# A DeepFM forward pass on one core: the last two batch blocks in another order, small sums on GpSimd, and wider matmuls in two more blocks

**Profile.** The page is one execution under the profiler, slowest core; times in us unless marked ns, Lnnn a source line. Parts: engine busy times, 40 slices in busy tenths (PEclk is TensorE's granted clock), DMA queues, the critical chain, the costliest instruction groups (busy, mean ns, idle before and its releaser), DMA issues.

```text
span 138.4 us, 7757 instructions
## 1 busy us (share of the span) xinstructions
PE 107.4 (78%) x3136; PEld 82.0 (59%) x3136; DVE 69.2 (50%) x378; ACT 16.0 (12%) x82; POOL 95.6 (69%) x105
## 2 busy tenths in 40 slices
PE   2035865998898989897859886977969864999983
PEld 1001114667484756686749764857758652999872
DVE  3311152218384657555646662826646551646672
ACT  0000510010103102110211012010211020111111
POOL 1777778777877777777877777777777787777200
PEclk9999999999999999999999999999999999599999
DMA  1799999111111111111111121111111121011100
GB/s 31 187 307 366 361 370 312 23 17 17 20 14 23 20 15 20 17 17 20 23 16 16 20 22 15 16 19 22 15 17 20 15 20 18 14 19 19 15 5 1
DMA packets 7206, 8.67 MB, mean 63 GB/s; under 512 B 2774, under 2 KB 5287, under 8 KB 7171
## 3 DMA queue, kind: packets, MB, share of 16 engines
q10 hardware_dynamic: 3047, 6.33, 13.4%
q0 software_dynamic: 3232, 1.71, 11.4%
q1 hardware_dynamic: 892, 0.15, 0.6%
HBM read 8.18 MB, written 0.00 MB: 59 GB/s over the span
## 4 chain that ended last, share of the span: by engine, by line
POOL 60%; issue 20%; PE 10%; DMA 4%; DVE 3%; ACT 0%; DVEq 0%
POOL quad_rows L222 55%; POOL pair_rows L222 6%; PE ps L393 5%; DMA quad_rows<-cyclic,row_id 3%; PE ps L418 3%; PE ps L432 1%; DMA first_slot<-first_slots 1%; DVE h_t L333 1%; DVE r L362 0%; DVE r L330 0%; DVE x_t L276 0%; DVE emb_sum L281 0%; PE ps_row L452 0%; ACT probs L493 0%; DVE h_t L353 0%
## 5 line engine op out<-in xcount | busy, mean ns | idle before, releaser
L222 POOL DMA_INDIRECT quad_rows<-cyclic,row_id x93 | 87.8, 944 | 28.4 <-issue 28.4
L393 PE MATMUL ps<-w_sb,x_t 128*32 128x128 f32 (+1 forms) x1120 | 40.3, 279 | 11.2 <-DVE x_t L276 10.8
L393 PEld LDWEIGHTS ps<-w_sb,x_t 128*32 128x32 f32 (+1 forms) x1120 | 30.0, 111 | 17.6 <-DVE x_t L276 16.8
L418 PE MATMUL ps<-w_sb,h_t 128*32 128x128 f32 x1024 | 33.9, 287 | 5.9 <-DVE h_t L333 3.2
L418 PEld LDWEIGHTS ps<-w_sb,h_t 128*32 128x32 f32 x1024 | 29.7, 116 | 10.8 <-issue 9.3
L384 PE MATMUL ps<-w_sb,x_t 128*32 128x256 f32 (+1 forms) x336 | 27.2, 446 | 10.4 <-DVE x_t L309 5.6
L276 DVE STREAM_TRANSPOSE x_t<-quad_rows 128x32 f32<-128x32 f32 x96 | 17.7, 199 | 24.1 <-DMA quad_rows<-cyclic,row_id 23.3
L384 PEld LDWEIGHTS ps<-w_sb,x_t 128*32 128x32 f32 (+1 forms) x336 | 10.5, 121 | 22.2 <-DMA w_sb<-w 9.3
L330 DVE TENSOR_SCALAR r<-ps 128x128 f32<-128x128 f32 (+1 forms) x34 | 8.9, 263 | 14.7 <-PE ps L384 7.8
L432 PE MATMUL ps<-w_sb,h_t 128*32 128x64 f32 x512 | 11.5, 227 | 0.3 <-DVE h_t L353 0.3
L222 POOL DMA_INDIRECT pair_rows<-cyclic,row_id x8 | 7.7, 959 | 4.9 <-DVE row_id L251 2.7
(11 more groups left out here) (40 smaller groups left out, 52.1 us busy)
## 6 DMA issues: line engine op xcount, KB each, us to landing
quad_rows<-table SPq DMA_DIRECT2D x288, 0.1 KB
w_sb<-w ACTq DMA_DIRECT2D x7, 512.0 KB, 9.3
w_sb<-w ACTq DMA_DIRECT2D x2, 1024.0 KB, 14.4
quad_rows<-table ACTq DMA_DIRECT2D x96, 0.1 KB
quad_rows<-cyclic,row_id POOLq DMA_INDIRECT x93, 3.1
w_sb<-w ACTq DMA_DIRECT2D x1, 312.0 KB
pair_rows<-cyclic,row_id POOLq DMA_INDIRECT x8, 3.3
spread<-spreads ACTq DMA_DIRECT2D x1, 128.0 KB, 11.0
```

Source lines behind the costliest of these rows:

```text
L222: pool.indirect_dma_start(out=dst, out_offset=None, in_=cyclic, in_offset=bass.IndirectOffsetOnAxis(ap=row_id[:, at:at + 1], axis=0),).the ...
L393: mm = nc.tensor.matmul(in_quarter(l0_halves(n)[half], j), x_t[0:rows_, k, cols[n]], quarter(w0_sb[0:rows_, k, :], j)[:, some], start=(i = ...
L418: mm = nc.tensor.matmul(in_quarter(l1_out, j), h1_t[:, n, c, :], quarter(w1_sb[:, c, :], j), start=False, stop=(c == M1 - 1), skip_group_c ...
```

**Starting point.**

| what | value |
|---|---|
| median of 3 runs | 139.9 us (139.71 to 142.28) |
| the profiled execution: its time, its span | 140.2 us, 138.4 us |
| busy: TensorE, VectorE, ScalarE, GpSimd | 107.4, 69.2, 16.0, 95.6 us |
| chain that ended last, by engine | POOL 60%, issue 20%, PE 10%, DMA 4%, DVE 3% |
| the two row-id operations on 14 columns ahead of the first gather (L248, L251) | 0.17 us each, begun at 2.53 and 2.74 |
| relu of layer one's second half in block 15 (L351) | 135.08 us |
| layer two of block 15 (L432) | 135.31 to 136.04 us |
| last sigmoid (L493) | 136.65 us |

**Task.**

```python
emb = emb_tables[f_idx, x_sparse]            # 512 x 26 x 32, rows picked from tables of 12500 rows
linear_logit = lin_tables[f_idx, x_sparse].sum(axis=1)
s = emb.sum(axis=1)
fm_logit = 0.5 * ((s * s).sum(axis=-1) - (emb * emb).sum(axis=(1, 2)))
h = concatenate([emb.reshape(512, 26 * 32), x_dense], axis=1)   # 832 + 13 inputs
h = relu(h @ W0 + b0)                        # 1024
h = relu(h @ W1 + b1)                        # 512
h = relu(h @ W2 + b2)                        # 256
out = sigmoid(linear_logit + fm_logit + (h @ Wout + bout)[:, 0])
```

**Change tried.**

- Row numbers of the first two gathers are worked out ahead of those of the next twelve.
- Blocks 6 and 14 join blocks 0 to 5 as whole blocks (256 columns a matmul in layer zero); block 14 leaves free the PSUM places that block 15's layers will write.
- Block 14's layer two runs on TensorE behind the last layer-zero slice of block 15, no longer ahead of its last three slices; VectorE's closing operation on it moves behind block 15's first relus.
- Block 15's layer one is computed in two halves of 64 columns a matmul, in different PSUM banks, by turns; the first half is complete before the last four chunks of the second.
- The logit of block 14 and the feature sum of block 15 stand between the two halves of block 15's layer two.
- Block 15's feature sum, linear sum and part sum run on GpSimd, in ten small operations, in place of five on VectorE.

```diff
@@ -18,7 +18,8 @@
 TAIL_SLICE = QUADS
 BLOCKS = 16
 RING = 4
-WHOLE = range(6)
+HEAD = 2
+WHOLE = (0, 1, 2, 3, 4, 5, 6, 14)
 QUARTERS = P // BLOCK
 BY_ROW = ((4, 7), (4, 11), (4, 15))
 LOADED = 32
...
@@ -175,6 +184,8 @@
 
         l1_out = ps2[:, 0, 0, 0:H2 // QUARTERS]
         l2_out = ps2[:, 1, 0, 0:H3 // QUARTERS]
+        l1_halves = [l1_out[:, 0:H2 // QUARTERS // 2], l0_split[BLOCKS % 2][0][:, H2 // QUARTERS // 2:H2 // QUARTERS]]
+        last_l2_out = l0_split[BLOCKS % 2][1][:, 0:H3 // QUARTERS]
         out_weight = spread[:, 0:H3 // QUARTERS]
         l1_bias = spread[:, H3 // QUARTERS:(H3 + H2) // QUARTERS]
         l2_bias = spread[:, (H3 + H2) // QUARTERS:]
...
@@ -226,8 +237,10 @@
 
             pool.wait_ge(ids_ready, 1)
             for at, (k, b) in enumerate(gather_order()):
+                if at == HEAD:
+                    pool.wait_ge(ids_ready, 2)
                 if at == FIRST:
-                    pool.wait_ge(ids_ready, 2)
+                    pool.wait_ge(ids_ready, 3)
                 if k == TAIL_SLICE:
                     gather(pair_gathered[b], pair_rows[:, b, :], at)
                 else:
...
@@ -235,23 +248,59 @@
                         pool.wait_ge(x_ready[b - RING], SLICES)
                     gather(gathered[b % RING][k], quad_rows[:, k, b, :], at)
 
+            n = BLOCKS - 1
+            half_rows = slice(n % 2 * PAIR, (n % 2 + 1) * PAIR)
+            pool.wait_ge(x_ready[n], SLICES)
+            last_lin = quad_rows[:, :, n, D:D + 1]
+            nc.gpsimd.tensor_tensor(emb_thirds[:], x_t[:, 0:3, cols[n]], x_t[:, 3:6, cols[n]], ALU.add
+                                    ).then_inc(last_emb_step, 1)
+            nc.gpsimd.tensor_tensor(lin_thirds[:], last_lin[:, 0:3], last_lin[:, 3:6], ALU.add
+                                    ).then_inc(last_lin_step, 1)
+            pool.wait_ge(last_emb_step, 1)
+            nc.gpsimd.tensor_tensor(emb_sum[:, cols[n]], emb_thirds[:, 0], emb_thirds[:, 1], ALU.add
+                                    ).then_inc(last_emb_step, 1)
+            pool.wait_ge(last_lin_step, 1)
+            nc.gpsimd.tensor_tensor(quad_lin[:, n:n + 1], lin_thirds[:, 0], lin_thirds[:, 1], ALU.add
+                                    ).then_inc(last_lin_step, 1)
+            pool.wait_ge(last_emb_step, 2)
+            nc.gpsimd.tensor_tensor(emb_sum[:, cols[n]], emb_sum[:, cols[n]], emb_thirds[:, 2], ALU.add
+                                    ).then_inc(last_emb_step, 1)
+            pool.wait_ge(last_lin_step, 2)
+            nc.gpsimd.tensor_tensor(quad_lin[:, n:n + 1], quad_lin[:, n:n + 1], lin_thirds[:, 2], ALU.add
+                                    ).then_inc(last_lin_step, 1)
+            pool.wait_ge(last_emb_step, 3)
+            nc.gpsimd.tensor_tensor(emb_sum[0:PAIR, cols[n]], emb_sum[0:PAIR, cols[n]],
+                                    x_t[0:PAIR, TAIL_SLICE, cols[n]], ALU.add).then_inc(last_emb_ready, 1)
+            pool.wait_ge(squares_ready, n + 1)
+            nc.gpsimd.tensor_scalar(part[:, n:n + 1], quad_sq[:, n:n + 1], -0.5, None, ALU.mult
+                                    ).then_inc(last_part_step, 1)
+            pool.wait_ge(last_lin_step, 3)
+            pool.wait_ge(last_part_step, 1)
+            nc.gpsimd.tensor_tensor(part[:, n:n + 1], part[:, n:n + 1], quad_lin[:, n:n + 1], ALU.add
+                                    ).then_inc(last_part_step, 1)
+            pool.wait_ge(last_part_step, 2)
+            pool.wait_ge(pair_part_ready, n // 2 + 1)
+            nc.gpsimd.tensor_tensor(part[half_rows, n:n + 1], part[half_rows, n:n + 1],
+                                    pair_part[half_rows, n // 2:n // 2 + 1], ALU.add).then_inc(last_part_ready, 1)
+
         @block.vector
         def _(dve):
             nc.vector.memset(warm[:], 0.0).then_inc(warm_set, 1)
             nc.vector.memset(weight[:], 0.5).then_inc(weight_set, 1)
             nc.vector.memset(zero_row[:], 0.0).then_inc(zero_row_set, 1)
 
-            def row_ids(piece, some):
-
-                raw, second = slot[piece][:, 0, :], slot[piece][:, 1, :]
+            def row_ids(piece, step, some, at):
+
+                raw, second = slot[piece][:, 0, some], slot[piece][:, 1, some]
                 dve.wait_ge(slot_loaded[piece], 16)
-                nc.vector.scalar_tensor_tensor(low[:, some], raw, float(VOCAB - 1), second, ALU.min, ALU.add
+                nc.vector.scalar_tensor_tensor(low[:, at], raw, float(VOCAB - 1), second, ALU.min, ALU.add
                                                ).then_inc(id_step, 1)
-                dve.wait_ge(id_step, piece + 1)
-                nc.vector.scalar_tensor_tensor(row_id[:, some], second, -float(VOCAB), low[:, some], ALU.add, ALU.max
+                dve.wait_ge(id_step, step)
+                nc.vector.scalar_tensor_tensor(row_id[:, at], second, -float(VOCAB), low[:, at], ALU.add, ALU.max
                                                ).then_inc(ids_ready, 1)
 
-            row_ids(0, slice(0, FIRST))
+            row_ids(0, 1, slice(0, HEAD), slice(0, HEAD))
+            row_ids(0, 2, slice(HEAD, FIRST), slice(HEAD, FIRST))
             raw, row0, byte0 = (single_slot[:, n, :] for n in range(3))
             dve.wait_ge(single_slot_loaded, 16)
             nc.vector.tensor_scalar(single_wrap[:], raw, 0.0, float(VOCAB), ALU.is_lt, ALU.mult).then_inc(single_step, 1)
...
@@ -262,7 +311,7 @@
             dve.wait_ge(single_step, 3)
             nc.vector.scalar_tensor_tensor(first_byte[:], single_wrapped[:], float(ROW_BYTES), byte0, ALU.mult, ALU.max
                                            ).then_inc(first_bytes_ready, 1)
-            row_ids(1, slice(FIRST, GATHERS))
+            row_ids(1, 3, slice(0, GATHERS - FIRST), slice(FIRST, GATHERS))
             nc.vector.memset(s_sq[:], 0.0).then_inc(zeroed, 1)
 
             def turn_quads(n, places):
...
@@ -316,6 +365,20 @@
             dve.wait_ge(opened, 2)
             nc.vector.tensor_copy(l1_out, l1_bias).then_inc(l1_biased, 1)
             nc.vector.tensor_copy(l2_out, l2_bias).then_inc(l2_biased, 1)
+            def finish_rows(n, out_):
+
+                dve.wait_ge(l2_done, n + 1)
+                nc.vector.scalar_tensor_tensor(r3[:, n, :], out_, 0.0, out_weight, ALU.max, ALU.mult,
+                                               accum_out=dnn[:, n:n + 1]).then_inc(dnn_ready, 1)
+
+            def turn_layer_one(n, part_, wide, from_):
+                piece = slice(part_ * wide, (part_ + 1) * wide)
+                nc.vector.tensor_scalar(r2[:, n, piece], from_, 0.0, None, ALU.max).then_inc(r2_ready, 1)
+                dve.wait_ge(r2_ready, n + part_ + 1)
+                nc.vector.transpose(h2_t[:, n, part_ * wide // BLOCK:(part_ + 1) * wide // BLOCK, :],
+                                    r2[:, n, piece].rearrange("p (c i) -> p c i", i=BLOCK)
+                                    ).then_inc(h2_t_ready, 1)
+
             for n in range(BLOCKS):
                 more = n + 1 < BLOCKS
                 last = not more
...
@@ -333,36 +396,35 @@
                     nc.vector.transpose(h1_t[:, n, part_ * wide // BLOCK:(part_ + 1) * wide // BLOCK, :],
                                         r1[:, n, piece].rearrange("p (c i) -> p c i", i=BLOCK)
                                         ).then_inc(h1_t_ready, 1)
+                if last:
+                    finish_rows(n - 1, l2_out)
+                    for part_ in range(2):
+                        dve.wait_ge(l1_done, n + part_ + 1)
+                        turn_layer_one(n, part_, H2 // QUARTERS // 2, l1_halves[part_])
+                    finish_rows(n, last_l2_out)
+                    break
                 if n > 0:
                     dve.wait_ge(dnn_ready, n)
                     nc.vector.tensor_copy(l2_out, l2_bias).then_inc(l2_biased, 1)
                     finish_part(n - 1)
-                if more:
-                    if n % 2 == 0 and n + 2 < BLOCKS:
-                        turn_pair(n + 2)
-                    turn_quads(n + 1, [early])
+                next_to_last = n + 2 == BLOCKS
+                if next_to_last:
+                    nc.vector.tensor_copy(l1_halves[1], l1_bias[:, H2 // QUARTERS // 2:]).then_inc(last_biased, 1)
+                    nc.vector.tensor_copy(last_l2_out, l2_bias).then_inc(last_biased, 1)
+                if n % 2 == 0 and n + 2 < BLOCKS:
+                    turn_pair(n + 2)
+                turn_quads(n + 1, [early])
                 sum_block(n)
-                if more:
-                    turn_quads(n + 1, [early + 1])
+                turn_quads(n + 1, [early + 1])
                 dve.wait_ge(l1_done, n + 1)
-                for part_ in range(2 if last else 1):
-                    wide = H2 // QUARTERS // (2 if last else 1)
-                    piece = slice(part_ * wide, (part_ + 1) * wide)
-                    nc.vector.tensor_scalar(r2[:, n, piece], l1_out[:, piece], 0.0, None, ALU.max).then_inc(r2_ready, 1)
```

(104 more changed lines are left out.)

**Predicted.** GpSimd's gathers were taken to set the pace, with a serial TensorE and VectorE tail behind the last one. Sum: 139.9 - 0.45 + 0.2 - 0.05 = 139.6 us, expected between 138.7 and 140.3.

**Outcome.** The kernel now needs 3.1% more time.

The changed kernel takes 144.43 us (median of 4 runs, 144.34 to 144.46) against 140.03 us before in the same comparison: a ratio of 1.031, 95% interval 1.027 to 1.035. It is slower by some 4.4 us, where 139.6 us had been forecast. The profiled execution took 144.43 us, with a span of 142.6 us (138.4 before).

The account below looks back on a forecast made before the run.

Parts of the forecast that it names:

- The small sums on GpSimd have three us and should stay off the path.: End of the kernel: block 15's sums, moved to GpSimd, have three us to spare and add nothing to the time.
- GpSimd sets the pace: Up to the tail: GpSimd issues gather after gather, the last beginning at 128.20 us, and a serial TensorE and VectorE tail follows.
- The first relu of block 15 comes about 0.45 us sooner: Joint before the tail: with only one slice left behind the last transpose, this relu begins about 0.45 us before 131.94.
- The tail gives 0.2 us back: Block 15's layer one: the second half's relu begins 2.7 us after layer one's start, not 2.48, a loss of 0.2 us.
- The 2.7 us forecast for layer one at 21 ns a record: Block 15's layer one: 128 records of 64 columns at 21 ns take about 2.7 us, against 1.96 for 64 of 128.
- Shorter row-id operations at the start bring 0.05: Start of the kernel: shorter operations for the row ids save 0.05 us.
- The wider layer-zero matmuls of two more blocks were to bring nothing: Layer zero of blocks 6 and 14: wider matmuls move the same columns, so no gain.
- a clock of 0.53 in the tail: Tail: granted clock falls to 0.53, some 3 us of matmul work double, 142.9 us; slower by over 2% given 0.04.

**Why the prediction was wrong.**

The change made the kernel slower by 4.4 us (140.03 to 144.43), and the main cause is GpSimd's closing drain. In all seven traces GpSimd's DRAIN, the closing instruction of its queue, for which the barrier at the kernel's end waits, ended 8.3 us behind GpSimd's last instruction. Before, the last instruction was the last gather, which ended at 129.15 us, and the drain was over at 137.5 us, under the tail of the other engines. The change put ten small operations behind that gather, the last of which ended at 134.07 us; the drain was over at 142.4 us, and the kernel ended at 142.6 us, 4.75 us after its last store began, in place of 1.45. With only the sums put back on VectorE the changed kernel took 140.71 us. With only the sums moved to GpSimd, the kernel before took 144.99 us; with nothing but a single 0.10 us memset added on GpSimd behind block 15's layer one, it took 144.52 us in the one execution that was profiled.

- "The small sums on GpSimd have three us and should stay off the path." This is the step that failed. For the logit it held: the feature sum was ready at 133.26 us and TensorE used it at 136.03 us; the part sum was ready at 134.07 and used at 136.75. But the path to a result isn't the path to the end: the end also needs every engine's closing instruction, and the forecast followed only the values. The profile before had the drain in it, 23.3 us long and ending at 137.5 us, in the instructions of the program's closing line; the forecast had no term for it. In its place the runs showed 4.75 us between the last store and the end, against 1.45 before.
- "GpSimd sets the pace" held, and so did the interval of gathers as long as GpSimd had nothing else. That gathers could get longer was not foreseen: 952 ns each in place of 944, which moved the last one from 128.20 to 129.09 us, start included. As the ten operations wait for the rows of that last gather and the drain for them, this makes an estimated 0.9 of the 4.4 us. The two kernels that had the ten operations behind the gathers had slow gathers from the first one on; the five without them hadn't, among them one with a late memset and one with an early addition. Why, these runs don't tell.
- "The first relu of block 15 comes about 0.45 us sooner" was taken from one trace, in which the last two slices were transposed together behind the closing operation of block 14. In the three other traces with the old order the last transpose stood alone and had waited 0.18 to 0.36 us for its DMA: there was nothing to gain there. From the last gather's start to that relu, the old order took 3.74, 3.20, 3.22 and 3.94 us in four traces, the new one 3.42, 3.20 and 3.37 us in three. Any gain drowns in that scatter; the kernel with this order, layer one in one piece of 128 columns and the sums on VectorE took 0.999 of the time before (0.996 to 1.002).
- "The tail gives 0.2 us back" had the right sign and was too small. From the first relu to the last store the old order took 4.95 to 5.01 us, the halves by turns 5.34 and 5.49 us. The 2.7 us forecast for layer one at 21 ns a record came out near what was measured, 2.74 and 2.89 us, but by luck: the first 99 records went at 16 ns each, and then TensorE stood 0.47 and 0.64 us without a wait that the profile shows. The second half's relu began 2.78 and 2.94 us after layer one's start, in place of 2.48 before, so the term of 0.2 was 0.3 to 0.5 us; with layer one in one piece the stretch was 5.03 us.
- "Shorter row-id operations at the start bring 0.05" was nearly nothing: on two columns they took 0.16 us each in place of 0.17, and from the start of the first of them to the first gather it was 0.64 us in place of 0.67. The wider layer-zero matmuls of two more blocks were to bring nothing; they were not tried by themselves, but together with the new order and the shorter row ids they came to the 0.999 above.
- The way to slower that was named, a clock of 0.53 in the tail, didn't occur: at 132 to 137 us the granted clock was 1.00, the level of 2.4 GHz, in this trace and in the six others. The kernel came out slower than that case would have made it, for another reason.

The Trainium skill, *GPSIMD Engine Reference*, section "Elementwise — side-by-side cycle accounting", gives a two-input addition on GpSimd about 2.6 cycles an element (at 1.2 GHz, in its example) on top of a dispatch through two software steps, and keeps VectorE as the rule for elementwise work; by its figure 64 more columns are an estimated 0.14 us. The trace agrees: 0.24 us for 32 columns and 0.38 us for 96, with 0.18 to 0.19 us for one column, where VectorE took 0.14 to 0.16 us. So the ten operations were cheap enough, 2.3 us beside 6 us of tail; what made them dear was their place. The Trainium skill, *Perfetto Trace Analysis*, section "Sequencer-only Instruction (DRAIN, etc)", says that such an instruction's profiled time begins when its own semaphore waits are satisfied. That agrees with the drain of 23.3 us that began at 114.2 us with the last gather still 14 us away: read its end, not its length.

**What to carry to other kernels.**

An engine that was off the path may still be the one that ends the kernel: before giving it a last piece of work, look up when its closing instructions end and how far that lies behind its last one. Here GpSimd's distance was 8.3 us, so anything on it in the last 8 us of the kernel sets the end, however small; such work goes to an engine whose closing takes 0.3 us, or ahead of the gathers' end. A closing wait that the profile puts down to a queue with no work of its own is to be followed to the engine whose drain ends last.

**What the runs showed of the hardware.**

- GpSimd's closing drain ends 8.3 us after its last instruction, whether that is a gather, an addition or a memset, and also when the last gather had ended 5 us earlier; VectorE's and TensorE's take 0.27 us and ScalarE's 0.31 us. All seven kernels issue 101 indirect gathers; whether the 8.3 us depend on them wasn't tried.
- The same indirect gather takes 952 ns in programs that carry the ten small operations behind it, and 944 ns in five that don't, from the first gathers on, long before those operations run. The cause is open.
- 64-column matmul records in four quarters of the array ran at 16 ns each over 99 records (1.61 us), and then came a pause of 0.47 to 0.64 us ahead of the last 27. 64 records of 128 columns took 1.96 us without one. So halving the width left the stretch of layer one at 2.7 to 2.9 us where it had been 1.96.
